# The column state of a graph attention is added up by TensorE inside its transposes

## What was changed

GpSimd no longer makes the sum. TensorE multiplies each 128-column block of `col_hi`, and then that of `col_lo`, as weights with a float32r copy of the identity, and adds both up in bank 0: eight matmuls in place of four transposes. ScalarE makes the copy of the identity once, after the LSTM. On TensorE all 16 steps are written out, with no loop. TensorE's first sum waits for the end of the LSTM.

```diff
@@ pipeline
-    with eng.Fori(0, (NB - start) // unroll) as i:
-        for k in range(unroll):
-            step(Step(i * unroll + (start + k), start + k, i, unroll))
+    if start < NB:
+        with eng.Fori(0, (NB - start) // unroll) as i:
+            for k in range(unroll):
+                step(Step(i * unroll + (start + k), start + k, i, unroll))
@@ buffers
+        ident_r = carve(SR, 4096, P)
@@ gpsimd
             def gat_step(st):
-                if st.has(0):
-                    b = st.b(0)
-                    if isinstance(b, int) and b == 1:
-                        pool.wait_ge(h_split, SUB[SKIP + 1])
-
-                    if st.from_(0, 1):
-                        pool.wait_ge(gat["t1"], b)
-                    pool.tensor_tensor(HT, mixed(Chm, st, 0).bitcast(F32), mixed(Clm, st, 0).bitcast(F32),
-                                       ALU.add).then_inc(gat["col"], 1)
                 if st.has(1):
                     ln_scale(pool, st, 1, 1)
-            pool.wait_ge(h_split, SUB[SKIP] + 2 * SKIP)
@@ tensor
             def gat_step(st):
                 if st.has(0):
+                    b = st.b(0)
+                    if isinstance(b, int) and b == 0:
+                        pe.wait_ge(ident_ready, 1)
+                    if isinstance(b, int) and b % MIX == 0:
+                        pe.wait_ge(h_split, SUB[SKIP] + (2 * SKIP - 1, 2 * SKIP, 4 * SKIP - 1, 4 * SKIP)[b // MIX])
+                    if st.from_(0, 1):
+                        pe.wait_ge(gat["x_new"], b)
                     if st.from_(0, 2):
-                        pe.wait_ge(gat["s1"], st.b(0) - 1)
-                    back_to_rows(st, gat)
+                        pe.wait_ge(gat["s1"], b - 1)
+                    hh, hl = mixed(Chm, st, 0), mixed(Clm, st, 0)
+                    for c in range(CH):
+                        cs = slice(c * P, (c + 1) * P)
+                        pe.matmul(bank[0][:, cs], hh[:, cs], ident_r, start=True, stop=False)
+                        mm = pe.matmul(bank[0][:, cs], hl[:, cs], ident_r, start=False, stop=True)
+                    mm.then_inc(gat["t1"], 1)
...
-            pe.wait_ge(all_gates, SUB[SKIP + 1])
-            pipeline(pe, 8, 4, 4, gat_step, gat_between)
+            pe.wait_ge(h_split, SUB[SKIP + 1])
+            pipeline(pe, NB, 4, 4, gat_step, gat_between)
@@ scalar
             act.wait_ge(h_split, SUB[SKIP + 1])
+            act.activation(ident_r, ident[:, :], ACT.Copy).then_inc(ident_ready, 1)
             pipeline(act, 8, 4, 4, gat_step, gat_between)
```

More of the change, by code:

```diff
@@ L348, in program @@
         l2_o, l2_o_hi, l2_o_stats, l2_o_split = sem("l2_o"), sem("l2_o_hi"), sem("l2_o_stats"), sem("l2_o_split")
+        ident_ready = sem("ident_ready")
         causal_ready, mask_ready = sem("causal_ready"), sem("mask_ready")
```

## The program it belongs to

```python
h = jnp.maximum(_layernorm(x, axis=-1), 0.0)
x = x + _L0_gnn_ref(h, adj, ...)      # two graph convolutions, then LSTMs over windows of 1 to 4 rows
h = jnp.maximum(_layernorm(x, axis=-1), 0.0)
x = x + _L1_gnn_ref(h, adj, ...)
# _L1_gnn_ref:
Wh = jnp.einsum('bnf,fo->bno', h, W)
s1, s2 = Wh @ a1, Wh @ a2
e = s1[:, :, None] + s2[:, None, :]
e = jnp.where(e >= 0, e, ALPHA * e)
e = jnp.where(adj_matrix[None] == 0, -jnp.inf, e)
attention = jax.nn.softmax(e, axis=-1)
h_prime = jnp.einsum('bij,bjo->bio', attention, Wh)
```

## The kernel as it stood

| what | us |
|---|---|
| time, median of 3 (lowest to highest) | 924.62 (922.53 to 926.37) |
| the profiled execution, its time / its span | 922.63 / 920.9 |
| busy TensorE / VectorE / ScalarE / GpSimd | 803.4 / 695.5 / 585.1 / 260.7 |
| GpSimd's 16 sums of L483 | 34.8 |
| TensorE busy in 455 to 565 us of the span | 100.92 of 110 |

### Profiler output for the unedited kernel

The page is one execution under the profiler, slowest core; times in us unless marked ns, Lnnn a source line. Parts: engine busy times, 40 slices in busy tenths (PEclk is TensorE's granted clock), DMA queues, the critical chain, the costliest instruction groups (busy, mean ns, idle before and its releaser), DMA issues.

```text
span 920.9 us, 14598 instructions
## 1 busy us (share of the span) xinstructions
PE 803.4 (87%) x3980; PEld 634.3 (69%) x3980; DVE 695.5 (76%) x1853; ACT 585.1 (64%) x1209; POOL 260.7 (28%) x753
## 2 busy tenths in 40 slices
PE   3999997889999999996699999988887865999996
PEld 3888876667779998775466666666765643777774
DVE  4688865697777777777779899877766984877874
ACT  4365533797676667653688998864443644877773
POOL 4444410000000000002645445145640005544420
PEclk9899999999999999998579999999998996999999
DMA  8400000000000000000000000001000000001101
GB/s 231 113 0 0 0 1 1 0 1 0 1 0 2 0 1 1 0 1 1 0 1 1 1 1 0 1 1 46 0 1 0 0 0 1 19 29 36 35 23 47
DMA packets 21452, 13.73 MB, mean 15 GB/s; under 512 B 749, under 2 KB 19866, under 8 KB 21402
## 3 DMA queue, kind: packets, MB, share of 16 engines
q1 hardware_dynamic: 21402, 13.13, 5.0%
HBM read 8.94 MB, written 4.19 MB: 14 GB/s over the span
## 4 chain that ended last, share of the span: by engine, by line
PE 57%; DVE 16%; ACT 12%; issue 10%; POOL 4%; DMA 1%; DVEq 1%; ACTq 0%; SPq 0%; POOLq 0%
PE bank L307 14%; PE bank L309 13%; PE bank L308 13%; PE bank L681 7%; PE bank L524 5%; ACT scratch_f L901 3%; PE bank L687 3%; DVE scratch_f L1246 2%; ACT scratch_f L300 2%; ACT scratch_f L910 1%; ACT scratch_f L1056 1%; DVE x_stream L1311 1%; DVE ln_stats L263 1%; POOL ln_root L286 1%; DVE scratch_r L1461 1%
## 5 line engine op out<-in xcount | busy, mean ns | idle before, releaser
L901 ACT ACTIVATE scratch_f<-bank,lstm_bias 128x512 f32<-128x512 f32 (+1 forms) x252 | 147.3, 639 | 25.2 <-PE bank L309 18.6
L524 PE MATMUL bank<-ident,scratch_f 128*128 128x128 f32 x720 | 108.8, 290 | 50.6 <-ACT scratch_f L1056 17.7
L300 ACT ACTIVATE scratch_f<-x_stream,ln_bias,ln_rstd 128x128 f32 (+1 forms) x256 | 104.9, 483 | 58.4 <-POOL ln_bias L292 58.4
L524 PEld LDWEIGHTS bank<-ident,scratch_f 128*128 128x128 f32 x720 | 85.9, 148 | 73.3 <-issue 26.4
L483 POOL TENSOR_TENSOR scratch_f<-col_hi,col_lo 128x512 f32 (+1 forms) x16 | 34.8, 2175 | 309.1 <-DVE col_lo L1262 279.5
L307 PE MATMUL bank<-col_hi,scratch_r 128*128 (+2 forms) x252 | 94.3, 374 | 6.7 <-ACT scratch_f L901 4.2
L681 PE MATMUL bank<-scratch_f 128*128 128x512 f32 (+3 forms) x256 | 95.7, 517 | 3.5 <-DVE scratch_f L1295 3.5
L307 PE MATMUL bank<-scratch_r 128*128 128x512 f32 (+4 forms) x224 | 84.5, 377 | 12.0 <-DVE state_lo L1262 8.6
L308 PE MATMUL bank<-col_lo,scratch_r 128*128 (+2 forms) x252 | 93.5, 371 | 0.0
L309 PE MATMUL bank<-col_hi,scratch_r 128*128 (+2 forms) x252 | 93.0, 369 | 0.0
L307 PE MATMUL bank<-adjT_hi,scratch_r 128*128 128x512 f32 x192 | 78.9, 411 | 11.9 <-DVE scratch_r L1400 7.6
(11 more groups left out here) (193 smaller groups left out, 1948.2 us busy)
## 6 DMA issues: line engine op xcount, KB each, us to landing
x_stream<-in_x SPq DMA_DIRECT2D x16, 256.0 KB, 5.3
out_x<-x_stream SPq DMA_DIRECT2D x16, 256.0 KB, 2.3
adj_rows<-in_adj SPq DMA_DIRECT2D x2, 1024.0 KB, 5.7
scratch_f<-in_L_gnn_Whh SPq DMA_DIRECT2D x1, 768.0 KB, 9.6
scratch_f<-in_L_gnn_W SPq DMA_DIRECT2D x2, 128.0 KB, 2.2
scratch_f<-in_L_gnn_Wqkv SPq DMA_DIRECT2D x1, 192.0 KB, 3.3
scratch_f<-in_L_gnn_Wg SPq DMA_DIRECT2D x2, 64.0 KB, 5.6
gat_w<-in_L_gnn_W SPq DMA_DIRECT2D x1, 64.0 KB, 2.0
```

The costliest lines, as they stand in the source:

```text
L300: i = act.activation(N[:, st.ring(lag, ring), c, :], X[:, bass.ds(b, 1), c, :].rearrange("p o d -> p (o d)"), ACT.Relu, bias=nbias[:, r, c ...
L524: mm = pe.transpose(bank[bk][:, i * P:(i + 1) * P], s, ident[:, :])
L901: i = act.activation(tile_view(TG[:, k, g, :], p), tile_view(bank[4 * k + g], p), ACT.Tanh, bias=lstm_bias[:, p - 1, g:g + 1], scale=1.0 i ...
```

## Timing with the edit

Slower: a run takes 1.7% more time than it did.

The kernel takes 939.44 us (median of 4, 937.82 to 940.2) against 924.42 us before (922.53 to 926.37), a ratio of 1.0167 with a 95% interval of 1.0143 to 1.019: 15 us slower. The forecast was 926 us.

A forecast was written before the change was run, and what follows sets the result against it. TensorE was taken to bound the graph attention once its pipeline has filled. 5 us more there against 3.5 us back at the LSTM's end and in the filling made 1.5 us more: 926 us, range 920 to 932.

The forecast's parts named there:

- The steady attention is bound by TensorE: Graph attention with the pipeline filled: TensorE runs nearly without a gap, one idle piece of 0.61 us a step.
- GpSimd's sum is worth nothing in it: Steady graph attention: GpSimd's 2.1 us sum is ready long before it is needed, so removing it saves nothing there.
- In short form eight products cost 0.86 us: TensorE, each attention step: eight 128-column products at 0.108 us replace four transposes of 0.47 us, 0.39 us more.
- The strongest way to slower: TensorE's weight loads of every fourth word double each product to about 0.2 us, +1.2 us a step, 936 us.
- a part of 0.22: The chance the prediction gave to the whole kernel getting slower; within 0.5% had 0.64, faster 0.14.
- Whatever TensorE gets more lengthens the step: Graph attention: 0.39 us more on TensorE lengthens each of 12 to 13 of the 16 steps, 5 us.
- 3.5 us come back at the LSTM's end and in the filling: Without GpSimd's sums, 1.8 us back from a VectorE cast in the LSTM, 1.5 to 2 us at the attention's start.

## Review

### Why the prediction was wrong

The main cause, shown: TensorE loads the column state as weights with a stride of four words. Such a load takes 0.33 us instead of 0.19 us and the products follow each other every 0.233 us instead of every 0.11 us. With contiguous words as weights (those of another mix of tensors, and nothing else changed) the kernel took 921.18 us (ratio to before 0.9978, 0.9958 to 0.9998) where the change took 939.44 us.

- *The steady attention is bound by TensorE, and GpSimd's sum is worth nothing in it.* Half right. GpSimd's sum does not show there: VectorE's largest operations took 0.69 us each with it and without it. But TensorE was not alone in setting the step. In 100 us of the steady attention before, TensorE was busy for 93.8 us, VectorE for 92.2 and ScalarE for 91.2.
- *In short form eight products cost 0.86 us, 0.108 us each, 0.39 us more a step than the four transposes.* This is the step that failed. The figure came from graph-convolution products whose weights lie in consecutive words. Here the eight cost 1.90 us, and TensorE had 1.46 us more to do in a step. On contiguous weights they cost 0.92 us, so the figure itself was good and the carrying over was not.
- *The strongest way to slower: loading every fourth word doubles each product to about 0.2 us, 936 us.* This is what happened, and it deserved more than a part of 0.22, as no row of the kernel before has TensorE loading such a pattern. That its 936 us lies so near 939 is partly luck: it took 1.2 us a step where the later steps grew by 0.92, and it left out the clock. The Trainium skill (SBUF — State Buffer, in the section on Door 1, the port swizzle) says that the memory has 16-byte lines and that an access that crosses to a new line pays. Here every word lies in a line of its own, and the longer loads, 0.33 us against 0.19 us, fit that; no run with another stride tests it. The Trainium skill (TensorE: Matmul & The Clock Gate, section LDWEIGHTS) puts a load at columns / 1.2 ns, by which 128 columns would take 107 ns, an estimate; the 0.11 us from load to load with contiguous weights agrees, the 0.233 us of the strided ones is 2.2 times that.
- *Whatever TensorE gets more lengthens the step, 0.39 us each, 5 us in all.* Too simple. With contiguous weights 0.48 us more in each step cost nothing (9.93 us a step against 9.92), as TensorE had about as much in gaps where it waited for ScalarE and VectorE. With strided weights 1.46 us more lengthened the undisturbed step by 0.97 us, from 9.90 to 10.87.
- *The clock was not thought of.* Four attend groups (the eight products a step that apply the attention, 3.60 us at full clock) ran in part at 1.2 GHz and took 6.65 us more in all. Just before each, TensorE ran one-column products, had a wait of 0.35 to 0.52 us, and ran the slow 128-column products. The other groups have the same before them and keep the full clock, so why these four stays open. With 512 columns streamed through the same strided weights the stretches vanished (granted clock 1.00 from 500 to 600 us), and with contiguous weights too. The profile shows TensorE busy without a gap where the clock fell. The Trainium skill (TensorE: Matmul & The Clock Gate, section What's actually happening) says that the throttled state is the default and activity releases it; no run here separates what counts as activity.
- *3.5 us come back at the LSTM's end and in the filling.* Nearly right. From the first to the last tanh of the cell state the LSTM took 254.7 us before and 252.9 us after: the VectorE cast that ran beside GpSimd's sum went back from 2.25 to 0.43 us. From the LSTM's end to the first attend group the run with contiguous weights gained 1.2 us, not 1.5 to 2. In all it is 3.0 us faster than before.

The sum of the measured loss between the first and thirteenth attend group, in which half clock counts 6.65 us in four groups and 0.75 us in the first one (5.05 us against 4.30): apart from that the first step lost 1.5 us, the next ten 0.92 us each, and the last, which has none of the new products, was 0.6 us shorter. Together this is 17.5 us, 10.1 of them for the loads and 7.4 for the clock. The forecast had 5 us for the first and nothing for the second.

That strided loads behind 128-column products are what lets the clock fall rests on three runs' traces, one execution each. In total time the clock's part was not separated: with 512-column products from the sixth tensor on the kernel took 936.88 us, and the interval of its ratio to before overlaps that of the change.

### What to carry to other kernels

Before an operand is made TensorE's weights, look at how its words lie: a price taken from products with contiguous weights does not hold for every fourth word. Count a change on the busiest engine against that engine's own gaps, and look how full the others are before one engine is called the bound. Where TensorE gets short products that are paced by their loads, look at the granted clock in windows of a few microseconds, as slices of 23 us hide it.

### What the runs showed of the hardware

A weight load with a stride of four words costs the same whether 128 or 512 columns are streamed behind it at full clock: 0.233 and 0.235 us a product. At half clock 128 columns still follow each other every 0.234 us, so the load's price did not change with the clock; 512 columns then set the pace with 0.43 us. TensorE's timeline of the run with wide products from the sixth tensor on, at a granted clock of 0.50:

```profile
467.28 0.43 PE L712 MATMUL bank<-scratch_r,col_lo 128*128 128x128 f32 x1
467.51 0.44 PE L711 MATMUL bank<-scratch_r,col_hi 128*128 128x128 f32 x1
```

GpSimd's 2.1 to 2.5 us sum of two SBUF tensors slows some of VectorE's work beside it. Four additions of 128x128 took 2.81 us in all with the sum running and 0.90 us without it, and a cast at the LSTM's end 2.25 us and 0.43 us. In the steady attention, where VectorE mostly reads PSUM, its operations of 128x512 took 0.69 us beside the sum and without it. Here the additions before, and the cast and the additions after, VectorE's timeline.

```profile
429.56 2.81 DVE L1384 TENSOR_TENSOR scratch_f<-adj_rows,ident 128x128 f32<-128x128 f32 x4
```

```profile
392.14 0.43 DVE L1264 CAST scratch_r<-scratch_f 128x512 fp32r<-128x512 f32 x1
...
429.53 0.90 DVE L1391 TENSOR_TENSOR scratch_f<-adj_rows,ident 128x128 f32<-128x128 f32 x4
```

The Trainium skill (GPSIMD Engine Reference, section Key points) says that GpSimd shares its SBUF interfaces with VectorE and contends with instructions in a two-port mode or with two SBUF inputs. The additions, with two SBUF inputs, agree. The cast has one input and took 0.43 us where a two-input subtraction of the same size took 0.69 us, which fits a two-port mode but does not show it.
